# A transformer block in sixteen steps: V's third product in two pieces, transposes and norm links in another order

### Which function is being tuned?

```python
mod = silu(c) @ W_mod + b_mod
sh_msa, sc_msa, g_msa, sh_mlp, sc_mlp, g_mlp = split(mod, 6)
x = x + g_msa * attention(layernorm(x) * (1 + sc_msa) + sh_msa)   # 16 heads of 64, W_qkv, softmax, W_out, b_out
x = x + g_mlp * (gelu((layernorm(x) * (1 + sc_mlp) + sh_mlp) @ W1 + b1) @ W2 + b2)
```

### What does the change do?

In the middle steps the third of V's four products is cut at its two chunks of 128 channels: three matmuls before the second tile's scores, three after them. One more part of the second tile's transposes stands ahead of the first tile's two low parts of attention. In the first step GpSimd shifts the next step's rows before it normalises the first tile's probabilities, VectorE makes their low part before the second tile's maxima, and ScalarE makes their high part before the fourth copy of V. In the last step VectorE normalises the second tile's rows before the first maxima and makes their low part before the second maxima, and ScalarE makes the high part before the third copy of V.

```diff
 # TensorE
-            def values(u, this):
+            def values(u, this, chunks=range(DC)):
                 t, n = divmod(u, 2)
-                bank = BANK[f"v{u}"]
-                hold(pe, *drained[bank])
+                bank, first, final = BANK[f"v{u}"], chunks[0] == 0, chunks[-1] == DC - 1
+                if first:
+                    hold(pe, *drained[bank])
...
-                                for c in range(DC)], v_done[u])
+                                for c in chunks], v_done[u] if final else None, first, final)
...
                 values(1, this)
                 rows1_transposed(nxt)
                 rows2_transposed(prev)
+                values(2, this, range(0, 1))
                 scores(1, this)
-                values(2, this)
+                values(2, this, range(1, 2))
                 values(3, this)
 # ScalarE, first step
                 split_high(V_PARTS + 4)
+
+                act.wait_ge(v_done[3], this.made)
+                high_part(h1_hi, h1, h1_made, h1_hi_made, nxt.made)
                 take_v(3, this)
-
-                high_part(h1_hi, h1, h1_made, h1_hi_made, nxt.made)
                 exp(1, this)
 # ScalarE, last step
                 exp(0, this)
+                high_part(h2_hi, h2, h2_made, h2_hi_made, prev.made)
                 take_v(2, this)
-                high_part(h2_hi, h2, h2_made, h2_hi_made, prev.made)
                 take_v(3, this)
 # VectorE, first step
                 sums(0, this)
+                h1_low(nxt)
                 maxima(1, this)
                 subtract(1, this)
-                h1_low(nxt)
 # VectorE, middle steps
-                transpose_probs(1, range(0, 1), this)
+                transpose_probs(1, range(0, 2), this)
                 att_low(0, 0, this)
                 att_low(0, 1, this)
-                transpose_probs(1, range(1, 4), this)
+                transpose_probs(1, range(2, 4), this)
 # VectorE, last step
+                ln2_rows(1, prev)
                 maxima(0, this)
-                ln2_rows(1, prev)
                 subtract(0, this)
                 scale2(STEPS - 2, prev)
                 sums(0, this)
+                h2_low(prev)
                 maxima(1, this)
                 subtract(1, this)
-                h2_low(prev)
 # GpSimd, first step
+                shift1(1, nxt)
                 normalise_probs(0, this)
-                shift1(1, nxt)
                 normalise_probs(1, this)
```

### Where does the old version spend its time?

The page is one execution under the profiler, slowest core; times in us unless marked ns, Lnnn a source line. Parts: engine busy times, 40 slices in busy tenths (PEclk is TensorE's granted clock), DMA queues, the critical chain, the costliest instruction groups (busy, mean ns, idle before and its releaser), DMA issues.

```text
span 698.6 us, 20300 instructions
## 1 busy us (share of the span) xinstructions
PE 666.0 (95%) x8518; PEld 628.4 (90%) x8518; DVE 523.7 (75%) x1027; ACT 341.8 (49%) x569; POOL 266.1 (38%) x321
## 2 busy tenths in 40 slices
PE   6979999999999999999999999999999999999897
PEld 5879898989989898998989999898999989899696
DVE  4555978869697786969878696886869778695553
ACT  3545625537273462726447272553727346371543
POOL 2022525254352624524262452425345252443322
PEclk9989999999999999999999999999999999999999
DMA  8622102020110202001020100102001020100101
GB/s 272 179 67 62 47 1 76 0 75 0 30 45 0 75 0 68 7 30 45 0 75 0 48 27 15 60 0 75 0 30 45 0 75 0 60 0 30 32 1 47
DMA packets 30146, 29.70 MB, mean 43 GB/s; under 512 B 4784, under 2 KB 28272, under 8 KB 30128
## 3 DMA queue, kind: packets, MB, share of 16 engines
q1 hardware_dynamic: 30128, 29.44, 13.8%
HBM read 25.11 MB, written 4.33 MB: 42 GB/s over the span
## 4 chain that ended last, share of the span: by engine, by line
PE 53%; DVE 25%; POOL 10%; issue 6%; ACT 4%; DMA 1%; SPq 0%; POOLq 0%; DVEq 0%
PE dense L305 44%; DVE probs_t L862 10%; PE att L305 5%; DVE att_lo L870 5%; POOL rstd L1066 4%; PE scores L305 3%; POOL o_buf L1093 3%; DVE probs L782 3%; DVE row_max L778 3%; ACT att_hi L585 2%; POOL x L1095 2%; DVE o_buf L875 1%; POOL var L1064 1%; DMA qk<-in_L_cond_W_mod_dram 1%; DVE stats L792 1%
## 5 line engine op out<-in xcount | busy, mean ns | idle before, releaser
L862 DVE STREAM_TRANSPOSE probs_t<-probs 32x256 f32<-32x256 f32 x448 | 195.1, 436 | 6.8
L305 PE MATMUL dense<-h_hi,wqkv_hi 128*128 128x256 f32 x512 | 147.2, 288 | 4.0 <-DVE h_lo L835 4.0
L305 PE MATMUL dense<-h_lo,wqkv_hi 128*128 128x256 f32 x512 | 146.5, 286 | 0.0
L305 PE MATMUL dense<-h_hi,wqkv_lo 128*128 128x256 f32 x512 | 146.3, 286 | 0.0
L585 ACT ACTIVATE qk<-dense 128x512 f32<-128x512 f32 x128 | 74.4, 593 | 127.3 <-PE dense L305 127.3
L305 PEld LDWEIGHTS dense<-h_hi,wqkv_hi 128*128 128x128 f32 x512 | 99.9, 195 | 5.0 <-issue 4.9
L305 PEld LDWEIGHTS dense<-h_lo,wqkv_hi 128*128 128x128 f32 x512 | 99.9, 195 | 0.0
L305 PEld LDWEIGHTS dense<-h_hi,wqkv_lo 128*128 128x128 f32 x512 | 99.9, 195 | 0.0
L1093 POOL TENSOR_TENSOR y_buf<-y_buf,gate 128x256 f32<-128x256 f32 x31 | 22.7, 733 | 197.8 <-DVE y_buf L875 197.8
L585 ACT ACTIVATE att_hi<-att 128x512 fp32r<-128x512 f32 x64 | 34.8, 595 | 116.7 <-PE att L305 116.7
L870 DVE TENSOR_TENSOR att_lo<-att,att_hi 128x512 fp32r<-128x512 f32 x64 | 41.4, 686 | 52.9 <-ACT att_hi L585 52.9
(11 more groups left out here) (99 smaller groups left out, 1557.5 us busy)
## 6 DMA issues: line engine op xcount, KB each, us to landing
gate<-gate_rows SPq DMA_DIRECT2D x64, 128.0 KB, 3.0
x_ln<-in_x_dram SPq DMA_DIRECT2D x16, 256.0 KB, 3.0
x_res<-in_x_dram SPq DMA_DIRECT2D x16, 256.0 KB, 2.7
out_dram<-y_buf SPq DMA_DIRECT2D x15, 256.0 KB, 2.2
gelu<-in_L_cond_W_dram SPq DMA_DIRECT2D x5, 256.0 KB, 2.8
qk<-in_L_cond_W_mod_dram SPq DMA_DIRECT2D x2, 512.0 KB, 5.9
v<-in_L_cond_W_qkv_dram SPq DMA_DIRECT2D x1, 1024.0 KB, 7.6
probs<-in_L_cond_W_qkv_dram SPq DMA_DIRECT2D x1, 1024.0 KB, 8.5
```

What stands on the lines that cost most here:

```text
L305: return nc.tensor.matmul(ps, a, b, start=start, stop=stop)
L862: last = nc.vector.transpose(dst, src[part * BLOCK:(part + 1) * BLOCK, :, c:c + BLOCK])
```

### How long did it take before?

| what | value |
|---|---|
| median of 3 runs | 701.39 us (701.35 to 702.01) |
| the profiled execution, its span | 700.35 us, 698.6 us |
| TensorE matmuls busy | 666.0 us (95%) |
| VectorE, ScalarE, GpSimd busy | 523.7 us (75%), 341.8 us (49%), 266.1 us (38%) |
| VectorE's transposes of probabilities (L862) | 448 instructions, mean 436 ns |
| chain that ended last, by engine | PE 53%, DVE 25%, POOL 10%, issue 6%, ACT 4%, DMA 1% |

### What was expected?

The prediction took TensorE, busy for 95% of the span, to bound the kernel. From 701.4 us it took 11 (middle steps), 4.5 (first) and 1 (last), giving about 685 us, range 680 to 692.

### Did it help?

Run time went down by 2.2%.

The changed kernel takes 685.86 us (685.71 to 686.13, 4 runs) against 701.37 us of the kernel before in the same comparison: 0.9777 of it (95% interval 0.976 to 0.9794), 15.5 us less. The profiled execution spans 683.9 us, before 698.6.

The account below looks back on a forecast made before the run.

Parts of the forecast that it names:

- 11 us from the middle steps: 14 middle steps: of 12.1 us of TensorE's waits for the subtraction and the transposes, 11 were expected to go.
- 4.5 from the first: First step: about 3.5 us of a low-part wait and up to 2.3 from faster matmuls, counted as 4.5 in all.
- 1 from the last: Last step: two low-part waits hold 3.7 us; later reduction, subtraction, exponential and copies leave 1 us net.
- the second scores' wait for the subtraction: Middle steps: 0.58 us each, 8.1 over 14; three V matmuls, about 0.4 to 0.7 us, were to cover it.
- the attention product's wait for them: Middle steps: 0.29 us each, 4.0 over 14; to disappear if transposes end 0.3 us sooner, expected 1.7 sooner.
- TensorE then runs through the step unless something new binds: Middle steps: with both waits removed TensorE would not stop, so 11 of 12.1 us were kept as gain.
- about 3.5 of the 4.0 us wait for the low part: First step: moving the shift and the low part earlier was to remove about 3.5 us of the longest low-part wait.
- if the idle time is what slowed them: First step: 24 matmuls behind the wait took 5.46 us, 0.23 each against 0.13; up to 2.3 us more might go.
- The feared way to slower: Every step: TensorE meets unready feed-forward inputs and GELU banks; later second scores add 0.7 us in 14 steps, near 706; slower 0.04.

### Why was the prediction right, and where its sizes were off?

The forecast was 685 us, by 11 us from the middle steps, 4.5 from the first and 1 from the last; measured were 685.86 us, and by the traces 9.80, 3.55 and 1.35.

**The main cause: two short waits of TensorE in each middle step.** The forecast said that three of V's matmuls cover the second scores' wait for the subtraction (8.1 us over 14 steps), and that transposes moved into VectorE's idle time remove the attention product's wait for them (4.0 us). Both held: VectorE's idle time ahead of attention's low parts went from 2.38 us to 0.21, and the transposes end 6.7 us after the start of the first attention product where they ended 8.5 after it. With these two parts alone the kernel took 691.65 us against 701.37, which is 9.7 of the 15.5 us. With V whole again the first wait came back in full (8.2 us) and the kernel took 691.26; with the transposes back the second did (4.0 us) and it took 690.91. The step is 41.30 us before, 40.94 with the split alone, 40.97 with the moved transposes alone, 40.61 with both: the gains add up, so it is not one ring that either part would have shortened.

**Its size was put too high.** The step that missed is that "TensorE then runs through the step unless something new binds", with 11 of the 12.1 us of waits kept. 9.80 came. Moving three matmuls, 0.70 us (0.23 each, where the forecast took the loop's mean of 0.13 as the least), ahead of the scores hid 0.62 of them, as the stretch from the second attention product to the second scores grew by 0.08. But the stretch from the second scores to the first attention product, from which they were taken, shrank by only 0.49 us. TensorE now comes to the feed-forward product, and then to the next step's queries, just as the low part of each is ready, and the list of waits doesn't show it. Timeline of the changed kernel, VectorE and TensorE, around the feed-forward product:

```profile
315.85 0.85 DVE L838 TENSOR_TENSOR h_lo<-h,h_hi 128x512 fp32r<-128x512 f32 x1
```

```profile
316.32 0.39 PE L305 MATMUL dense<-wqkv_lo,h_hi 128*128 128x512 f32 x1
316.55 0.39 PE L305 MATMUL dense<-wqkv_hi,h_lo 128*128 128x512 f32 x1
316.85 0.36 PE L305 MATMUL dense<-h_hi,w_hi 128*128 128x256 f32 x1
317.04 0.28 PE L305 MATMUL dense<-h_lo,w_hi 128*128 128x256 f32 x1
317.15 0.28 PE L305 MATMUL dense<-h_hi,w_lo 128*128 128x256 f32 x1
```

The low part ends at 316.70 and the product starts at 316.85. The starts stand 0.30 and 0.19 us apart where they are 0.23 and 0.12 apart without a stall: 0.14 us lost, and no idle time is booked, since the ends of the matmuls before (0.39 us long, started every 0.23) reach over the gap. The queries' product, 3 us later, shows the same:

```profile
319.01 0.68 DVE L838 TENSOR_TENSOR h_lo<-h,h_hi 128x512 fp32r<-128x512 f32 x1
```

```profile
319.68 0.28 PE L305 MATMUL dense<-h_hi,w_lo 128*128 128x256 f32 x1
319.83 0.36 PE L305 MATMUL dense<-h_hi,wqkv_hi 128*128 128x256 f32 x1
320.03 0.28 PE L305 MATMUL dense<-h_lo,wqkv_hi 128*128 128x256 f32 x1
```

Its low part ends at 319.69 and it starts at 319.83; starts 0.15 and 0.20 us apart instead of 0.12 lose 0.11 us more. Together that is 0.25 us in this step; other middle steps, early and late, show 0.26 to 0.28. Both delays are there in the run with V's split alone and in neither run with V whole: in the kernel before and with V whole again, the feed-forward product starts 0.70 and 0.71 us after its low part's end, and the starts are even. So V's split brings them. That the low parts are what is waited for is read from these times; no run made a low part earlier in a middle step. The first of the two takes 0.85 us beside GpSimd's work, the second 0.68 with GpSimd idle, so holding GpSimd there might win some of it back; that was not tried.

**The first step.** The forecast let about 3.5 of the 4.0 us wait for the low part go. Only 1.9 went:

```profile
41.13 0.36 PE L305 MATMUL dense<-h_hi,wqkv_hi 128*128 128x256 f32 x1 [2.04 <-DVE h_lo L838]
...
44.08 1.03 PE L389 MATMUL scores<-ident,probs 128*128 128x128 f32 x8
```

In the kernel before:

```profile
42.67 0.55 PE L305 MATMUL dense<-h_hi,wqkv_hi 128*128 128x256 f32 x1 [3.97 <-DVE h_lo L835]
...
47.92 1.42 PE L388 MATMUL scores<-ident,probs 128*128 128x128 f32 x8
```

The low part had come into the time of GpSimd's normalisation and took 2.29 us instead of 0.69. Holding that normalisation until the low part was made brought it back to 0.69 us, the wait to 0.45, and the kernel to 683.51 us. What the forecast gave to the clock, up to 2.3 us "if the idle time is what slowed them", was there: from the first of the 24 matmuls behind the wait to the instruction behind them it took 5.25 us before (42.67 to 47.92) and 2.95 after (41.13 to 44.08); the chain's rows for such stretches, like the 5.46 us before, reach about 0.2 us further. With the old order of the first step and its wait filled with spare matmuls they took 2.95 us too, against 4.45 without the filling, so it is the idle time that slows them. A gain of 1.9 + 2.3 us then met a new wait of 0.4 us for ScalarE's copy of the first queries, and the step had started 0.4 us later, in the loading; 3.55 was left against 4.5. That the term came so near is in part luck: the wait gave 1.6 us less than was counted, the clock 1.3 more than the 1.0 that 4.5 - 3.5 leaves for it, and the same old order cost 4.45 us for these matmuls in one kernel and 5.25 in the other.

**The last step** gave 1.35 us, forecast 1. The moved low part shortened the wait that it ends from 2.77 us to 0.72, and a new wait of 0.63 us for the second subtraction, which now ends later, took part of it back, as the forecast said. The other wait for a low part, 0.96 us at the end of the kernel, stayed.

The feared way to slower, that TensorE meets unready inputs in every step, did occur, but at about 0.25 us a step and not 0.7, and at low parts, not at GELU's banks.

### What carries over to other kernels?

Where the busiest engine loses a short wait in every step, look for work of its own that is ready and stands right behind the wait, and cut it to the wait's length; then ask what the work behind it needs: TensorE reaches that work sooner by the same amount, and may have to wait there. A stall can hide from a list of waits, so compare the distances between starts too. Two waits in one step can be separate though one chain runs through both: undoing each part alone shows whether they add up. A link moved to an earlier place also meets other neighbours: see which engine is at work there.

### What did the runs show of the hardware?

VectorE's subtraction of two operands in SBUF (128x512, 0.69 us alone) took 2.29 us when it started 0.16 us after a GpSimd multiplication of 1.90 us, and 0.69 us again when that multiplication was held back. It ended 0.55 us after GpSimd's had ended, so it had hardly moved while that ran. The Trainium skill, page "SBUF — State Buffer", section "Who interferes with whom", says that a VectorE instruction with two SBUF inputs contends with a GpSimd instruction that reads SBUF; the two runs agree, 2.29 us against 0.69.

TensorE's granted clock was 0.50 (1.2 GHz) in the 5.3 us behind an idle wait of 3.97 us in the kernel before, and 1.00 (2.4 GHz) behind an idle wait of 2.04 us in the changed one and behind the wait filled with spare matmuls. With the middle steps' parts alone, behind the same idle wait of 3.97 us, it was 0.50 over the first 15 of the 24 matmuls behind and 1.00 over the last eight, so the same order does not always pay the same price. The stretches behind the wait in the kernel before, in the changed one and with the middle steps' parts alone (from:to, us, busy us of TensorE's matmuls and weight loads, VectorE, ScalarE and GpSimd, and then the granted clock, DMA share and GB/s):

```profile
42.70:48.00 5.30, 5.30 (x25) 5.30 (x26) 2.35 (x4) 1.16 (x3) 2.22 (x1) 0.50 0.29 100
```

```profile
41.10:44.00 2.90, 2.87 (x24) 2.90 (x25) 2.84 (x3) 0.59 (x1) 0.00 (x0) 1.00 0.00 0
```

```profile
44.03:47.37 3.34, 3.34 (x16) 3.34 (x16) 2.39 (x4) 1.00 (x3) 1.38 (x1) 0.50 0.23 81
47.53:48.48 0.95, 0.95 (x11) 0.95 (x9) 0.00 (x0) 0.03 (x1) 0.68 (x1) 1.00 0.59 191
```

The Trainium skill, page "TensorE: Matmul & The Clock Gate", Part 1, says that the throttled clock is the default and that activity releases it; the filled wait agrees, 2.95 us for the 24 matmuls against 4.45.
